# Two items per transpose: X laid out by item in a recommendation model's kernel

## The diff under test

X is laid out as (item, group of samples). The transpose of a fwd step takes two neighbouring items as its stationary operand, 128 columns instead of 64, and its result has the first item in partitions 0 to 63 and the second in partitions 64 to 127. Two copies by ScalarE put the even and the odd ones into R, whose layout is the same. A fwd step covers eight items instead of four, so there are four steps a segment instead of seven; the last has three items, and its last item is transposed alone.

```diff
-FWDS = -(-ITEMS // CHUNK)
+FWD_ITEMS = 2 * CHUNK
+FWDS = -(-ITEMS // FWD_ITEMS)
...
-    top = ITEMS - CHUNK * f
-    return range(max(0, top - CHUNK), top)
+    top = ITEMS - FWD_ITEMS * f
+    return range(max(0, top - FWD_ITEMS), top)
+
+
+def fwd_half(f):
+
+    return -(-len(fwd_columns(f)) // 2)
...
-    steps += halves(b[18:19]) + fwd_steps(n, 0, 2)
-    steps += halves(b[19:20])[:1] + fwd_steps(n, 2, 5) + b[19:20] + fwd_steps(n, 5, 7) + b[20:21]
+    steps += halves(b[18:19]) + fwd_steps(n, 0, 1)
+    steps += halves(b[19:20])[:1] + fwd_steps(n, 1, 2) + b[19:20] + fwd_steps(n, 2, 3) + b[20:21] + fwd_steps(n, 3, 4)
...
-        X = sb("X", [P, SEG_UNITS[0] * UNIT // S, ITEMS], F32)
+        X = sb("X", [P, ITEMS, SEG_UNITS[0] * UNIT // S], F32)
...
-            return X[32 * s:32 * s + rows, q:q + GROUPS], gp[32 * s:32 * s + rows, h % 2, :, :, at_s]
+            return X[32 * s:32 * s + rows, :, q:q + GROUPS].rearrange("p n q -> p q n"), gp[32 * s:32 * s + rows, h % 2, :, :, at_s]
...
-                    rows, cols = WIDE[seg] // S, fwd_columns(f)
-                    src = tp[0:rows, tp_bank(st), 0:len(cols) * P].rearrange("q (n s m) -> q n s m", s=S, m=ITEM_PITCH)
-                    act.activation(R[0:rows, cols[0]:cols[-1] + 1], src[:, :, :, 0:ITEMS], ACT.Copy,
-                                   scale=2.0).then_inc(tp_act, 1)
+                    rows, cols, half = WIDE[seg] // S, fwd_columns(f), fwd_half(f)
+                    for lane, count in enumerate((half, len(cols) - half)):
+                        src = tp[lane * rows:(lane + 1) * rows, tp_bank(st), 0:count * P].rearrange(
+                            "q (n s m) -> q n s m", s=S, m=ITEM_PITCH)
+                        last = act.activation(R[0:rows, cols[0] + lane:cols[-1] + 1:2], src[:, :, :, 0:ITEMS],
+                                              ACT.Copy, scale=2.0)
+                    last.then_inc(tp_act, 1)
...
-                    for i, n in enumerate(fwd_columns(f)):
-                        last = pe.transpose(tp[0:rows, tp_bank(st), i * P:i * P + GRAM_M], X[0:GRAM_M, 0:rows, n],
+                    cols, half = fwd_columns(f), fwd_half(f)
+                    for i in range(half):
+                        n = cols[0] + 2 * i
+                        both = X[0:GRAM_M, n:min(n + 2, ITEMS)].rearrange("p n q -> p (n q)")
+                        last = pe.transpose(tp[0:both.shape[1], tp_bank(st), i * P:i * P + GRAM_M], both,
                                             ident[0:GRAM_M, 0:GRAM_M])
```

## What the kernel has to compute

```python
x = numerical_input                       # 2048 x 13
for w, b in bot_params:                   # 13 -> 512 -> 256 -> 128
    x = relu(x @ w.T + b)
bottom = x
emb = vmap(lambda tbl, idx: tbl[idx])(emb_tables, categorical_inputs.T)   # 26 tables x 12500 rows x 128
concat = concatenate([bottom[:, None, :], transpose(emb, (1, 0, 2))], axis=1)   # 2048 x 27 x 128
inter = einsum('bnd,bmd->bnm', concat, concat)      # the pair products of the 27 items
inter_flat = inter[:, ti, tj]                       # lower triangle: 351 pairs
y = concatenate([bottom, inter_flat, pad], axis=1)  # 480
for w, b in top_params[:-1]:              # 480 -> 1024 -> 1024 -> 512 -> 256
    y = relu(y @ w.T + b)
return y @ w.T + b                        # -> 1
```

## The kernel as it stood

| what | value |
|---|---|
| time, median of 3 | 636.82 us |
| the profiled execution's own time | 636.22 us |
| its span | 634.4 us |
| mean granted TensorE clock | 0.976 of full speed |
| TensorE matmul, busy | 590.3 us, 93% |
| TensorE weight load, busy | 560.4 us, 88% |
| VectorE, busy | 431.8 us, 68% |
| ScalarE, busy | 364.7 us, 57% |
| GpSimd, busy | 410.7 us, 65% |
| ScalarE writes of X (L563), 512 | 128.4 us, 251 ns each |
| VectorE adds into X (L653), 512 | 135.8 us, 265 ns each |
| TensorE transposes of X (L831), 216 | 30.2 us |
| chain that ended last | PE 80%, POOL 7%, ACT 5%, issue 3%, DVE 3%, DMA 3% |

### Its profile

The page is one execution under the profiler, slowest core; times in us unless marked ns, Lnnn a source line. Parts: engine busy times, 40 slices in busy tenths (PEclk is TensorE's granted clock), DMA queues, the critical chain, the costliest instruction groups (busy, mean ns, idle before and its releaser), DMA issues.

```text
span 634.4 us, 12796 instructions
## 1 busy us (share of the span) xinstructions
PE 590.3 (93%) x4688; PEld 560.4 (88%) x4688; DVE 431.8 (68%) x1237; ACT 364.7 (57%) x1020; POOL 410.7 (65%) x425
## 2 busy tenths in 40 slices
PE   1888749998999999999999999999999999999997
PEld 0566538998999999999899989999999999998997
DVE  4676866888777767777676768676776677675322
ACT  4788855776566555655566646555655555654211
POOL 6777777777777777777777777777777777300000
PEclk9988958998999999999999999999999999999999
DMA  4443692299837983599439972898279835873390
GB/s 128 134 123 107 181 350 55 56 367 397 317 113 251 325 315 115 175 329 324 174 102 316 324 261 51 300 332 316 55 241 329 314 117 162 313 278 122 138 366 28
DMA packets 30706, 139.57 MB, mean 220 GB/s; under 512 B 8851, under 2 KB 9107, under 8 KB 18355
## 3 DMA queue, kind: packets, MB, share of 16 engines
q1 hardware_dynamic: 17332, 111.46, 48.4%
q0 software_dynamic: 13312, 27.29, 15.4%
HBM read 126.12 MB, written 12.59 MB: 219 GB/s over the span
## 4 chain that ended last, share of the span: by engine, by line
PE 80%; POOL 7%; ACT 5%; issue 3%; DVE 3%; DMA 3%; ACTq 0%; POOLq 0%
PE mp L717 21%; PE mp L719 20%; PE mp L718 20%; PE gp L822 9%; POOL G L423 6%; PE tp L806 5%; PE tp L831 4%; ACT staged L503 2%; DMA G<-tables,idx_all 2%; DMA raw<-wstream 1%; PE tp L842 1%; ACT R L571 1%; ACT X L563 1%; DVE B L589 1%; ACT A L506 0%
## 5 line engine op out<-in xcount | busy, mean ns | idle before, releaser
L423 POOL DMA_INDIRECT G<-tables,idx_all x416 | 408.0, 981 | 134.1 <-issue 118.8
L503 ACT ACTIVATE staged<-mp,biases 128x256 f32<-128x256 f32 (+1 forms) x200 | 100.1, 500 | 160.5 <-PE mp L719 155.7
L563 ACT ACTIVATE X<-gp 32x108 f32<-32x108 f32 (+1 forms) x512 | 128.4, 251 | 57.5 <-PE gp L822 47.9
L653 DVE TENSOR_TENSOR X<-gp,X 32x108 f32<-32x108 f32 (+1 forms) x512 | 135.8, 265 | 21.3 <-ACT X L563 14.3
L822 PE MATMUL gp<-E 128*123 128x256 f32 x512 | 85.6, 291 | 11.5 <-DVE E L592 9.2
L717 PE MATMUL mp<-B,W 128*128 128x256 f32 (+1 forms) x272 | 81.3, 299 | 2.3 <-DVE B L589 1.1
L592 DVE SCALAR_TENSOR_TENSOR E<-E,tp 128x512 fp32r<-128x512 f32 (+1 forms) x128 | 75.0, 586 | 11.8 <-ACT E L557 9.5
L822 PEld LDWEIGHTS gp<-E 128*123 128x123 f32 x512 | 70.1, 189 | 14.1 <-DVE E L592 7.9
L719 PE MATMUL mp<-B,W 128*128 128x256 f32 (+1 forms) x272 | 76.3, 280 | 0.0
L718 PE MATMUL mp<-B,W 128*128 128x256 f32 (+1 forms) x272 | 76.2, 280 | 0.0
L717 PE MATMUL mp<-A 128*128 128x256 f32 x256 | 75.0, 293 | 0.0
(11 more groups left out here) (87 smaller groups left out, 1285.5 us busy)
## 6 DMA issues: line engine op xcount, KB each, us to landing
Wring<-w_split SPq DMA_DIRECT2D x42, 1024.0 KB, 5.8
A<-w_split SPq DMA_DIRECT2D x42, 1024.0 KB
G<-tables,idx_all POOLq DMA_INDIRECT x416
raw<-wstream SPq DMA_DIRECT2D x12, 512.0 KB, 6.1
w_split<-Wring SPq DMA_DIRECT2D x6, 1024.0 KB, 8.6
w_split<-A SPq DMA_DIRECT2D x6, 1024.0 KB, 8.8
raw<-wt SPq DMA_DIRECT2D x5, 512.0 KB, 3.9
raw<-xt SPq DMA_DIRECT2D x2, 384.0 KB, 3.9
```

The costliest lines, as they stand in the source:

```text
L423: pool.indirect_dma_start(loaded(U, j), None, tables, bass.IndirectOffsetOnAxis(idx_all[:, at:at + 1], 0)).then_inc(gathered[U % 2][k], 16)
L503: last = act.activation(staged[:, (ns - 1) % 2, 0:w], mp[:, mp_bank(st), 0:w], ACT.Relu, bias=biases[:, col:col + 1])
L563: act.activation(dst, src[:, :, 0], ACT.Copy).then_inc(gp_act, 1)
L653: last = dve.tensor_tensor(dst, src[:, :, 1], dst, ALU.add)
```

## On the chip

About level: a run takes 0.34% more time than it did.

The kernel became slower, by a third of a percent. Over 20 runs each the median went from 636.08 to 638.36 us; the ratio is 1.0034, with a 95% interval of 1.0021 to 1.0046. The profiled execution's span is 636.8 us against 634.4.

What follows compares the result with a forecast made beforehand. TensorE was taken to bound the kernel from about 140 us (93% busy over the span), with GpSimd close behind. The sum was 636.8 - 12 (transposes) + 2 (waiting for gathered rows) = 627 us, range 623.5 to 632.5.

Steps and rivals of the forecast that it cites:

- the halved transposes: Transposes out of X, 3.26 us a segment before: fourteen loads take 1.5 us, saving 1.7 us a segment, 12 us over seven.
- 2 us given back to waiting for gathers: Six savings before the last gather, 10 us, against GpSimd's slack of 10.1 us: TensorE waits at places, about 2 us.
- strongest way to the other side: Scattered writes double both X passes, VectorE 89% busy, TensorE waits for split operands: about 645 us; chance of slower 0.05.
- a moderate lengthening costs nothing: Copies and adds writing X, 251 and 265 ns, now scattered at 256 bytes: somewhat longer writes add 0 us.
- a weight load of 128 columns to go at the pace of one of 64: In the transposes out of X: each load stays at 0.109 us, so fourteen take 1.5 us a segment.
- The copies into R: Copies of the transposes' results into R in the fwd steps: about as long in total as before.
- GpSimd close behind: GpSimd nearly bounds too: 416 gathers need 408.0 us plus 118.8 us of issue, one every 1.27 us; 10.1 us waiting.
- Doubled copies and coarser steps in the head: In the head, adds into Z and doubled copies per step (2 x 0.52 us) keep the pace: 0 to 2 us.

## Looking back

### Why the prediction was wrong

The prediction was 627 us: 12 us less for the halved transposes, 2 us given back to waiting for gathers, and nothing for the writes into the new layout. Measured was 638.36 us. Its strongest way to the other side, dearer writes that hold up TensorE, is what happened, at a smaller size (380 ns and not 530 a write on VectorE) and with a small chance given to it.

**The main cause: single-element writes of X, 256 bytes apart.** The new layout puts neighbouring elements of a write 256 bytes apart. In the changed kernel a write of 108 elements takes 354 ns on ScalarE (251 before) and 380 ns on VectorE (265 before), 512 times each, and this costs 11.1 us of the whole (sure to about 3.5 us). Turning only the order of elements inside each write, so that they go in runs of four (16 bytes), with layout, transposes, steps and waits as changed, brought the writes back to 251 and 262 ns and the kernel from 638.36 to 627.28 us. The new layout with the old transposes took 645.12 us, where the kernel before took 636.31 beside it.

The Trainium skill, in "SBUF — State Buffer" (the note on SBUF cachelines under Door 1), says that SBUF works in 16-byte lines, that at least two accesses should fall in one line, and that each step to a new line is paid for. The trace agrees: 108 elements in 108 lines of their own took 103 ns more than in runs of 16 bytes on ScalarE, about 1 ns an element.

**The step that failed: "a moderate lengthening costs nothing", read from engines that are 57% and 68% busy.** The lengthening was moderate, by about 40%, and it cost 11.1 us where the prediction's sum had nothing. But 57% and 68% are averages over the span, and the writes are not paid at the average place. In the head and beside the first segment's blocks ScalarE and VectorE also split the weights. There TensorE waits for them. Timelines in the head, of the kernel before and of the kernel after (start us, duration us, engine, line; in brackets the idle time before it and what ended it):

```profile
77.24 3.37 DVE L653 TENSOR_TENSOR X<-gp,X 32x108 f32<-32x108 f32 x12
...
85.88 2.07 PE L822 MATMUL gp<-E 128*123 128x256 f32 x8 [5.38 <-DVE E L592]
```

```profile
79.68 4.60 DVE L662 TENSOR_TENSOR X<-gp,X 32x108 f32<-32x108 f32 x12
...
85.13 2.77 DVE L598 TENSOR_TENSOR A<-raw,A 128x256 fp32r<-128x256 f32 x8 [0.39 <-ACT A L533]
87.93 0.69 DVE L601 SCALAR_TENSOR_TENSOR E<-E,tp 128x512 fp32r<-128x512 f32 x1
...
89.05 2.07 PE L831 MATMUL gp<-E 128*123 128x256 f32 x8 [6.53 <-DVE E L601]
90.69 6.23 DVE L662 TENSOR_TENSOR X<-gp,X 32x108 f32<-32x108 f32 x16 [1.69 <-ACT X L569]
```

Twelve adds into X take 4.60 us instead of 3.37, and the splits of the weights and of the gathered rows stand behind them in VectorE's queue. From 80 to 105 us TensorE's waits for VectorE's writes of E and X are 11.3 us, against 7.5 before the change and 6.8 with runs of four. The same in the first segment's part, kernel after:

```profile
154.85 0.74 PE L831 MATMUL gp<-E 128*123 128x256 f32 x4 [1.84 <-DVE X L662]
...
155.68 1.06 ACT L533 ACTIVATE A<-raw 128x1024 fp32r<-128x1024 f32 x1 [1.37 <-DMA raw<-wstream]
156.65 1.45 ACT L569 ACTIVATE X<-gp 32x108 f32<-32x108 f32 x4
156.77 1.43 DVE L598 TENSOR_TENSOR A<-raw,A 128x256 fp32r<-128x256 f32 x4 [0.47 <-ACT A L533]
158.12 1.49 DVE L662 TENSOR_TENSOR X<-gp,X 32x108 f32<-32x108 f32 x4
...
158.70 0.27 ACT L563 ACTIVATE E<-tp 128x128 fp32r<-128x128 f32 x1
158.85 1.44 ACT L569 ACTIVATE X<-gp 32x108 f32<-32x108 f32 x4
...
160.61 0.29 DVE L601 SCALAR_TENSOR_TENSOR E<-E,tp 128x128 fp32r<-128x128 f32 x1
160.81 1.53 DVE L662 TENSOR_TENSOR X<-gp,X 32x108 f32<-32x108 f32 x4
160.95 0.92 PE L831 MATMUL gp<-E 128*123 128x256 f32 x4 [3.96 <-DVE E L601]
```

A weight split (1.06 us) and four copies (1.45 us) stand in ScalarE's queue before its part of the split of the gathered rows (158.70), and on VectorE a weight split (1.43 us) and four adds (1.49 us). Only behind them comes the last split into E, for which the product has waited 3.96 us. In the kernel before, TensorE waited in this part (105 to 170 us) for gathered rows (3.6 us) and one bank (0.2 us), and not for VectorE's writes of E or X. This wait is not the writes' alone: ScalarE began its weight split only at 155.68, after 1.37 us of waiting for the weights' DMA, and a kernel whose writes went in runs of four by blocks of four items, at 253 and 266 ns, had a wait of 4.18 us at the same product. What ties the time to the writes is the pair of kernels that differ in the order of elements alone: there the wait at this product is 1.27 us with runs of four. Part of the loss in this stretch is clock: between the first transposes out of X of the head and of segment 1, TensorE is idle for 8.48 us at a mean granted clock of 0.89, and with runs of four for 6.83 us at 0.92. An estimate from these numbers: 1.65 us of idle time and 0.11 x 74.86 - 0.08 x 70.64 = 2.6 us of lost clock, of the 4.2 us by which the stretch is longer.

With scattered writes in only the first 8 of the 32 units, worked in the head and beside the first segment's blocks, the kernel still took 635.5 us, so 8.2 of the 11.1 us are paid there.

**The delay here also reaches GpSimd.** It gathers a unit only after the transposes of the unit two before it. In the kernel after it stood still once for 5.99 us, in its own timeline:

```profile
182.00 0.95 POOL L429 DMA_INDIRECT G<-tables,idx_all  x1 [5.99 <-PE tp L815]
```

With runs of four its waits for TensorE's transposes of G are 1.5 us in all, against 11.8 us with the scattered writes. Before the change they were 10.1 us, in 17 waits of at most 1.5 us, so the total hardly rose with the scattered writes; what is new is the one long pause. Whether it costs time of its own was not tried.

**Right in kind, sized too high: the gain of the transposes.** The prediction took a weight load of 128 columns to go at the pace of one of 64, and that held: four take 0.46 us where eight took 0.87. With cheap writes the fwd steps of later segments come every 66.38 us instead of 67.56, which saves 1.2 us, and not the 1.7 that was summed from the transposes alone. The waits of TensorE between 214 and 549 us in the kernel with runs of four (us, times, longest) show where part of it went:

```profile
PE tp L815 <- DVE B L598: 3.6, 5, 0.7
```

The four steps stand close to the back steps, and the next gathered rows wait 0.7 us a segment for a bank that VectorE empties. With scattered writes only 0.7 us is left a segment: VectorE's last adds into X come 0.40 us late for the first load of the transposes, and there are further short waits for VectorE. The kernel with runs of four took 627.28 us, near the predicted 627; the prediction's sum is that of a kernel whose writes cost nothing more. That it comes so near is luck in part: the gain of 1.7 us a segment was 1.2, and the 2 us given back to waiting for gathered rows were not paid, since TensorE waits 4.6 us for them in all with runs of four and 4.2 us before. The copies into R, taken to stay the same in total, take 30.0 us instead of 27.0.

**GpSimd close behind: right.** The prediction put GpSimd close behind TensorE. It has 52 gathers a segment. With runs of four it works almost without a pause: its waits for TensorE's transposes of G fell from 10.1 to 1.5 us in all, and 52 gathers take it 66.3 to 66.4 us in the later segments, the same as the segments themselves. TensorE does not yet wait for gathered rows there (none is among its waits between 214 and 549 us), so the two are balanced. That a faster TensorE alone would hardly gain more is argued from this and was not tried.

**Doubled copies and coarser steps in the head: not at fault, as predicted.** With them and cheap writes the head's fwd steps start at 91.84 us (92.41 before) and from there to the first transposes out of X of segment 1 it takes 70.64 us (71.20 before).

### What to carry to other kernels

When a layout is changed for the engine that reads it, cost the engines that write it element by element: the order of elements within an instruction can often be turned so that neighbours are written together and the scatter falls on the side where it costs less. Here it cost nothing on the reading side, and one line was worth 11.1 us. An engine's mean busy share says nothing about the stretch where it does double duty; look at its share in the windows that hold the added work, and at who waits for it there. A saving found on the busiest engine is worth only what the stage's other engines let it keep.

### What the runs showed of the hardware

- The price of a scattered write depends on the side. A ScalarE copy of 32x108 float32 from PSUM into SBUF took 354 ns when it wrote single elements 256 bytes apart, 251 ns when it wrote runs of four and read PSUM 1024 bytes apart, and 250 ns before the change, when its 108 elements stood side by side. A VectorE add with its SBUF operand and output in these orders took 377, 262 and 262 ns.
- The stationary operand's step matters for its load, less than the writes': 128 columns took 150 ns side by side and 212 ns at 16 bytes; 64 columns took 117 ns side by side, 141 ns at 16 bytes and 139 ns at 108 bytes. In a row of transposes the loads overlap: four of 128 columns took 0.46 us side by side and 0.56 us at 16 bytes.
